# VectorE's order within a tile: xs first, the recurrence between the taps, and the gate one tile later

### What is the reference?

```python
zxbcdt = hidden_states @ in_proj_w.T              # gate z, x, B, C, dt
xBC = silu(conv(xBC) + conv_b)                    # causal, 4 taps
dt = softplus(dt + dt_bias)
xs, Adt = x * dt[..., None], A * dt
L = exp(segment_sum(Ac))                          # Ac: Adt by chunk
Gm = einsum('bcihn,bcjhn->bhcij', C, B)
Y_diag = einsum('bhcij,bcjhd->bcihd', Gm * L, xs)
states = einsum('bckhn,bhck,bckhd->bchdn', B, decay_states, xs)
states = ...                                      # S[c] = S[c-1] * decay[c] + states[c]
Y_off = einsum('bckhn,bchdn,bhck->bckhd', C, states, exp(A_cumsum))
y = Y_diag + Y_off + D * x
y = y * silu(gate)                                # then a norm by group, out_proj
```

### What does the change do?

VectorE's list in a tile becomes: xs of tile n; the gate of tile n-1 (until now POOL's); L times G; taps 0 and 1 of the next x; the recurrence; tap 2; then as before. The recurrence is eight multiply-adds of 64 columns, each from the state before, in place of five instructions of 256 columns, one of them the copy of the first state. That copy is now ScalarE's, behind the exp of `e2`, and the recurrence waits for it. ScalarE also splits the output weights before it writes the skip term.

```diff
@@ -518,7 +519,8 @@
 
             def off(n):
 
-                e.wait_ge(rec, done(5 * (n + 1)))
+                e.wait_ge(s0_ok, done(n + 1))
+                e.wait_ge(rec, done(2 * (n + 1)))
                 for b in range(BATCH):
                     for c in range(NST):
                         t = (b * CPB + c + 1) * P
...
@@ -771,7 +773,7 @@
                 a.then_inc(l_relu, 1)
 
             def decay_exps(n):
-                e.wait_ge(rec, done(5 * n))
+                e.wait_ge(rec, done(2 * n))
                 e.activation(dec[:, :, :], Ab[:, :, P - 1::P].rearrange("p h c -> p c h"), ACT.Exp).then_inc(dec_ok, 1)
                 e.wait_ge(wexp_ok, done(n + 1))
                 e.wait_ge(xsd_ok, done(n))
...
@@ -779,6 +781,12 @@
                 e.wait_ge(l_relu, done(n + 1))
                 for h in range(HPT):
                     e.activation(L[:, h, :, :], L[:, h, :, :], ACT.Exp, scale=-1.0).then_inc(l_ok, 1)
+
+            def first_state(n):
+
+                e.wait_ge(pe_st, done(n + 1))
+                e.wait_ge(pe_off, done(n))
+                e.activation(S[:, :, 0, :], pw_st[:, :, 0, :], ACT.Copy).then_inc(s0_ok, 1)
 
             def decay_start(n):
                 e.wait_ge(s_e2, 16 * HPT * (n + 1))
...
@@ -873,9 +881,10 @@
                     m, n = m0 + 1 + j, n0 + j
                     first_tap(m, g + 1)
                     split_x(m + 1)
+                    wo_split(n - 1, j - 1)
                     skip(n - 1, m - 1)
-                    wo_split(n - 1, j - 1)
                     decay_start(n - 1)
+                    first_state(n - 1)
                     tanh_x(m, n, g + 1)
                     split_z(m + 1)
                     tanh_z(m, j, g * CH)
...
@@ -886,9 +895,10 @@
                     first_tap(m, g + 1)
                 if not last:
                     split_x(m + 1)
+                wo_split(n - 1, TPG - 1)
                 skip(n - 1, m - 1)
-                wo_split(n - 1, TPG - 1)
                 decay_start(n - 1)
+                first_state(n - 1)
                 if not last:
                     tanh_x(m, n, g + 1)
                     split_z(m + 1)
...
@@ -1036,24 +1046,16 @@
                 e.wait_ge(pe_st, done(n + 1))
                 e.wait_ge(pe_off, done(n))
                 e.wait_ge(dec_ok, done(n + 1))
-                d4 = dec[:, :, :].rearrange("p (b c) h -> p b c h", b=BATCH)
-
-                def heads(t):
-                    return t.rearrange("p b (h d) -> p b h d", h=HPT)
-
-                def decayed(c, before):
-                    e.tensor_tensor(heads(S[:, :, c, :]), heads(before),
-                                    d4[:, :, c, :].unsqueeze(3).to_broadcast([P, BATCH, HPT, HD]),
-                                    ALU.mult).then_inc(rec, 1)
-
-                decayed(1, pw_st[:, :, 0, :])
-                e.tensor_copy(S[:, :, 0, :], pw_st[:, :, 0, :]).then_inc(rec, 1)
-                e.wait_ge(rec, done(5 * n + 1))
-                e.tensor_tensor(S[:, :, 1, :], S[:, :, 1, :], pw_st[:, :, 1, :], ALU.add).then_inc(rec, 1)
-                e.wait_ge(rec, done(5 * n + 3))
-                decayed(2, S[:, :, 1, :])
-                e.wait_ge(rec, done(5 * n + 4))
-                e.tensor_tensor(S[:, :, 2, :], S[:, :, 2, :], pw_st[:, :, 2, :], ALU.add).then_inc(rec, 1)
+                e.wait_ge(s0_ok, done(n + 1))
+                for c in range(1, NST):
+                    if c > 1:
+                        e.wait_ge(rec, done(2 * n + c - 1))
+                    for b in range(BATCH):
+                        for h in range(HPT):
+                            d = slice(h * HD, (h + 1) * HD)
+                            i = e.scalar_tensor_tensor(S[:, b, c, d], S[:, b, c - 1, d], dec[:, b * CPB + c, h:h + 1],
+                                                       pw_st[:, b, c, d], ALU.mult, ALU.add)
+                    i.then_inc(rec, 1)
 
             def y_direct(n):
 
...
@@ -1067,6 +1069,11 @@
                 ev = e2[:, :, :].rearrange("p (b c) n -> p b c n", b=BATCH)[:, :, 1:CPB, :]
                 e.tensor_tensor(ev.rearrange("p b c n -> p b (c n)"), ev.rearrange("p b c n -> p b (c n)"),
                                 pw_st.rearrange("p b c n -> p b (c n)"), ALU.mult).then_inc(e2_off, 1)
+
+            def gate(n, k):
+
+                e.wait_ge(y_add, done(n + 1))
+                e.tensor_tensor(y[:, ds(k, 1), :], y[:, ds(k, 1), :], yt[:, :].unsqueeze(1), ALU.mult).then_inc(y_ok, 1)
 
             def gate_last(n):
 
...
@@ -1218,26 +1225,35 @@
                 e.tensor_tensor(G[:, :, :], pw[:, :, :], triu.unsqueeze(1).to_broadcast([P, CH, P]),
                                 ALU.mult).then_inc(g_ok, 1)
                 silu_x(m0 + 1)
-                with e.Fori(1, TPG) as j:
+
+                def step(j, first=False):
                     m, n = m0 + 1 + j, n0 + j - 1
+                    x_dt(n)
+                    if not first:
+                        gate(n - 1, j - 2)
                     times_g(n, g)
-                    x_dt(n)
-                    taps_x(m)
+                    taps_x(m, (0, 1))
                     recur(n)
+                    taps_x(m, (2,))
                     silu_x(m)
                     silu_z(n + 1, j)
                     y_carried(n)
                     y_direct(n)
+
+                step(1, True)
+                with e.Fori(2, TPG) as j:
+                    step(j)
                 m, n = m0 + TPG + 1, n0 + TPG - 1
+                x_dt(n)
+                gate(n - 1, TPG - 2)
                 if last:
-                    x_dt(n)
                     x_decayed(e, n)
                 times_g(n, g)
                 if not last:
-                    x_dt(n)
-                if not last:
-                    taps_x(m)
+                    taps_x(m, (0, 1))
                 recur(n)
+                if not last:
+                    taps_x(m, (2,))
                 if last:
                     prepare_early(g)
                 y_direct(n)
...
@@ -1393,7 +1409,7 @@
                 e.tensor_tensor(w_exp[:, :, :], Ab[:, :, P - 1::P].rearrange("p h c -> p c h"), a_col[:, :, :],
                                 ALU.subtract).then_inc(wexp_ok, 1)
 
-            def gated(n, k):
+            def add_carried(n):
 
                 e.wait_ge(y_diag, done(n + 1))
                 e.wait_ge(e2_off, done(n + 1))
...
@@ -1402,8 +1418,6 @@
                 e.tensor_tensor(yk, yk, ev, ALU.add).then_inc(y_add, 1)
                 e.wait_ge(y_add, done(n + 1))
                 e.sem_inc(e2_free, 1)
-                e.wait_ge(z_ok, done(n + 1))
-                e.tensor_tensor(y[:, ds(k, 1), :], y[:, ds(k, 1), :], yt[:, :].unsqueeze(1), ALU.mult).then_inc(y_ok, 1)
 
             def ff_low_1(i, rows):
                 e.wait_ge(m_hi1, done(i + 1))
...
@@ -1442,7 +1456,7 @@
                     exponents(n)
                     low_z(m + 1)
                     low_o(n - 1, j - 1)
-                    gated(n - 1, j - 1)
+                    add_carried(n - 1)
                 m, n = m0 + TPG + 1, n0 + TPG
                 if not last:
                     x_decayed(e, n - 1)
```

More of the change, by code:

```diff
@@ L226, in build @@
         rec = sem("state_step")
+        s0_ok = sem("first_state_ready")
         gl_ok = sem("L_times_G_ready")
@@ L718, in _ @@
             for s in (h_hi_ok, wdt_hi_ok, wx_hi_ok, wz_hi_ok, wo_scaled, wo_hi_ok, dt_exp, a_exp, tap0, tap0c, th_x, th_c,
-                      th_z, l_relu, l_ok, dec_ok, wst_ok, e2_ok, y_skip, yhi_ok, yhi_early, ysq_ok, m_xhi, m_bhi, m_fhi, m_hi1, m_hi3, m_hi2, m_th, m_ghi):
+                      th_z, l_relu, l_ok, dec_ok, wst_ok, s0_ok, e2_ok, y_skip, yhi_ok, yhi_early, ysq_ok, m_xhi, m_bhi, m_fhi, m_hi1, m_hi3, m_hi2, m_th, m_ghi):
                 e.sem_inc(s, 1)
@@ L1236, in group @@
                 if not last:
-                    x_dt(n)
+                    taps_x(m, (0, 1))
+                recur(n)
                 if not last:
-                    taps_x(m)
-                recur(n)
+                    taps_x(m, (2,))
                 if last:
```

### Where does the old version spend its time?

The page is one execution under the profiler, slowest core; times in us unless marked ns, Lnnn a source line. Parts: engine busy times, 40 slices in busy tenths (PEclk is TensorE's granted clock), DMA queues, the critical chain, the costliest instruction groups (busy, mean ns, idle before and its releaser), DMA issues.

```text
span 1940.0 us, 33260 instructions
## 1 busy us (share of the span) xinstructions
PE 1792.6 (92%) x10359; PEld 1486.4 (77%) x10359; DVE 1506.6 (78%) x1505; ACT 1150.4 (59%) x2125; POOL 786.9 (41%) x696
## 2 busy tenths in 40 slices
PE   5998999899998999899989999999989998699998
PEld 4777787778877787778777877778777877578877
DVE  7888868887887868886898688886888688884444
ACT  2687737773777547773878377654777377632221
POOL 1365215541555135531664155513553165333310
PEclk8999999999999999999999999999999999899999
DMA  4334214330434033411433043403342143302210
GB/s 143 120 122 122 66 44 132 111 114 5 133 100 143 19 91 107 137 65 43 130 113 114 5 134 112 132 16 92 115 128 65 44 136 108 96 11 72 77 32 38
DMA packets 68294, 173.98 MB, mean 90 GB/s; under 512 B 9168, under 2 KB 20720, under 8 KB 60080
## 3 DMA queue, kind: packets, MB, share of 16 engines
q1 hardware_dynamic: 68272, 173.69, 29.7%
HBM read 171.04 MB, written 2.62 MB: 90 GB/s over the span
## 4 chain that ended last, share of the span: by engine, by line
PE 38%; issue 22%; DVE 15%; ACT 10%; DMA 7%; POOL 6%; DVEq 1%; SPq 1%; ACTq 1%; POOLq 0%
DMA e<-acum_scr 7%; ACT L L769 4%; PE pd L538 4%; PE pd L540 4%; PE pd L539 4%; DVE u L989 3%; PE px L439 3%; PE px L441 3%; PE px L440 3%; POOL yt L1402 3%; PE pz L439 3%; PE pz L440 3%; PE pz L441 3%; PE pw L504 2%; DVE ysum L1097 2%
## 5 line engine op out<-in xcount | busy, mean ns | idle before, releaser
L1023 DVE TENSOR_TENSOR L<-L,G 128x1024 f32<-128x1024 f32 x128 | 272.3, 2166 | 117.9 <-ACT L L781 117.9
L769 ACT ACTIVATE L<-Ab,a_col 128x128 f32<-128x128 f32 x1024 | 306.4, 390 | 13.1 <-POOL a_col L1389 8.8
L989 DVE SCALAR_TENSOR_TENSOR u<-px,convx,u 128x1022 f32<-128x1022 f32 (+2 forms) x216 | 275.3, 1274 | 19.1 <-DVE u L989 9.9
L439 PE MATMUL pz<-hT_hi,wz_hi 128*128 128x512 f32 (+1 forms) x664 | 274.2, 413 | 0.9 <-DVE u L989 0.9
L439 PE MATMUL px<-hT_hi,wx_hi 128*128 128x512 f32 (+1 forms) x664 | 267.8, 403 | 0.9 <-DVE u L989 0.8
L441 PE MATMUL pz<-hT_hi,wz_lo 128*128 128x512 f32 (+1 forms) x664 | 261.4, 394 | 0.0
L441 PE MATMUL px<-hT_hi,wx_lo 128*128 128x512 f32 (+1 forms) x664 | 261.3, 393 | 0.0
L440 PE MATMUL pz<-hT_lo,wz_hi 128*128 128x512 f32 (+1 forms) x664 | 260.2, 392 | 0.0
L440 PE MATMUL px<-hT_lo,wx_hi 128*128 128x512 f32 (+1 forms) x664 | 259.9, 391 | 0.0
L1379 POOL TENSOR_TENSOR wz_lo<-wz_raw,wz_hi 128x512 fp32r<-128x512 f32 x73 | 116.2, 1592 | 258.4 <-ACT wz_hi L730 258.4
L538 PE MATMUL pd<-wo_hi,y_hi 128*128 128x512 f32 x512 | 204.5, 399 | 2.1 <-DVE y_lo L1085 2.1
(11 more groups left out here) (167 smaller groups left out, 3798.6 us busy)
## 6 DMA issues: line engine op xcount, KB each, us to landing
Ab<-acum_scr SPq DMA_DIRECT2D x64, 1024.0 KB, 8.5
e<-acum_scr SPq DMA_DIRECT2D x128, 256.0 KB, 7.3
wx_raw<-in_wpair SPq DMA_DIRECT2D x73, 256.0 KB, 3.0
wz_raw<-in_wpair SPq DMA_DIRECT2D x73, 256.0 KB, 3.1
wo_raw<-in_wo SPq DMA_DIRECT2D x64, 256.0 KB, 2.6
wx_raw<-in_w1T SPq DMA_DIRECT2D x10, 256.0 KB, 2.9
wz_raw<-in_w3T SPq DMA_DIRECT2D x10, 256.0 KB, 2.9
wo_raw<-in_w2T SPq DMA_DIRECT2D x10, 256.0 KB, 2.9
```

Source lines behind the costliest of these rows:

```text
L439: e.matmul(ps[0:rows, b, :], w_hi[:, k, 0:rows], hT_hi[:, k, t], start=(k == 0), stop=False)
L769: a = e.activation(L[:, h, c, :], Ab[:, h, c * P:(c + 1) * P], ACT.Relu, bias=a_col[:, c, h:h + 1], scale=-1.0)
L989: e.scalar_tensor_tensor(u3[:, :, back:LEN], ps[:, :, 0:LEN - back], w(TAPS - 1 - back), u3[:, :, back:LEN], ALU.mult, ALU.add).then_inc(s ...
L1023: e.tensor_tensor(L[:, h, :, :], L[:, h, :, :], G[:, :, :], ALU.mult).then_inc(gl_ok, 1)
```

### How fast was the old version?

| | before |
|---|---|
| time, median of 3 runs | 1940.79 us (1933.47 to 1950.07) |
| span of the profiled execution | 1940.0 us |
| PE (TensorE) busy | 1792.6 us, 92% |
| DVE (VectorE) busy | 1506.6 us, 78% |
| ACT (ScalarE) busy | 1150.4 us, 59% |
| POOL busy | 786.9 us, 41% |
| DMA | 173.98 MB, mean 90 GB/s |

### Did it help?

Run time went up by 11.3%.

| | before | after |
|---|---|---|
| time, median | 1940.74 us (4 runs) | 2159.97 us (4 runs, 2152.84 to 2177.31) |
| ratio, 95% interval | | 1.1134 (1.1078 to 1.1189) |
| span of the profiled execution | 1940.0 us | 2151.0 us |
| PE / DVE / ACT / POOL busy | 1792.6 / 1506.6 / 1150.4 / 786.9 us | 1870.8 / 1491.5 / 1165.2 / 811.8 us |

The kernel is 11.3% slower, 219 us by the medians. VectorE does 15 us less than before and ScalarE 15 us more, so the time is not in more work for either. TensorE is busy for 78 us more with the same 10359 matmuls: its mean granted clock, as a share of 2.4 GHz, is 0.941, and was 0.985 (by these means some 255 us at its lower level of 1.2 GHz, and some 60 before). The page of the kernel after: the engines over 40 slices, then the chain that ended last, by engine and by line.

A forecast was written before the change was run, and what follows sets the result against it. The prediction took the loop through the e2 load to bound the kernel; 175 us in middle tiles, 26 in eighth and 12 in first tiles sum to 213, 1941 + 213 = 2154, put at 2150 us, range 2085 to 2200.

The forecast's parts named there:

- the loop that sets the tile: Middle tiles: e2 load, exp, tanh of x, y_carried, y_direct, POOL's sum yt, next e2 load; about 18 to 20 us.
- The tile that the forecast read: One middle tile before the change: copies issued at 583.87 us, exp at 595.14 after 5.97 us of idle ScalarE.
- 3.65 us a tile: Time added between e2's landing and the tanh of x: copy, eight recurrence instructions, one tap and hand-offs.
- hand-offs 0.2: Hand-offs in the lengthened loop of a tile, put at 0.2 us.
- 175 us in middle tiles: Six middle tiles in each of eight groups, 48 x 3.65 us.
- 26 in the eighth: Eighth tile of a group, same order before its last gate: about 3.2 us each, 26 us.
- 12 in the first: First tile of a group, load early: only moved tap and recurrence push the tanh, about 1.5 us each, 12 us.
- The states no longer wait for xsd: Outside the loop: with xs first, the states' wait for xsd, 92.8 us in all, goes away; e2 comes no sooner.
- L times G no longer shares its time with POOL's gate: Outside the loop: L times G, 2166 ns apiece, stops overlapping POOL's gate, for one more VectorE multiply a tile.
- the `e2` loop: The loop through the e2 load, exp, tanh of x and POOL's sum, said to set the tile at 18 to 20 us.
- the prediction's alternative: Transfers collide less, e2 lands over 3.6 us sooner than 11.3 us: about 1915 us; faster by over 1%, chance 0.03.

The follow-up runs named there:

- the third kernel: xs first and VectorE gate with the old recurrence, then L times G put back ahead of xs; 1929.22 us, ratio 0.995 against the kernel before.

### Why was the prediction right?

Forecast 2150 us (2085 to 2200), measured 2160 us. **The main cause** is that ScalarE's copy of the first state stands behind the exp of `e2`. With that, copy, recurrence and third tap all come between the landing of `e2` and the tanh of x, on the loop that sets the tile (4.44 us from exp to tanh instead of 0.96). The copy moved ahead of the exp, with all else of the change kept, took 1971.1 us (ratio 1.0177) instead of 2160.0; the recurrence part put alone on the kernel before took 2160.5 us (1.115), the whole loss.

*What sets the tile before.* The forecast read 5.97 us of ScalarE's idle time as a loop: landing, exp, tanh, silus, carried part, sum on POOL, next load. A second pass of 1.1 us behind the exp, with nothing else changed, cost 54 us (1.0263), so the loop is tight there. That is what made the sum possible: idle time whose end is followed by the loop's next step is not slack. The tile that the forecast read was an extreme one: its 11.3 us from the issue of the load to the exp and its 5.97 us of idle time are the longest of all 48 middle tiles, and the mean from issue to exp is 9.3 us. The sum used neither number, so this did no harm.

*The size of the lengthening.* Forecast 3.65 us a tile (copy 0.4, recurrence 1.75, tap 1.3, hand-offs 0.2). From exp to tanh the trace shows 0.96 us before and 4.44 after, so 3.48: copy 0.37, recurrence 1.75, tap 1.27. The eight small instructions came out as estimated together, 1.75 us. The middle tile grew by 3.2 us (18.93 to 22.15). Some of the difference is that the tanh came late in a part of the tiles already (1.2 to 3.0 us behind the exp in 9 of 48, where VectorE's taps were late), so the mean stretch grew by 3.4, not 3.48; and from the tanh to the next load it became 0.4 us shorter, from the load to the exp 0.4 us longer.

*The sum by place.* Forecast: 175 us in middle tiles, 26 in the eighth, 12 in the first, 213 in all. The traces, from exp to exp, give 129 + 18 = 147 us for the middle tiles, 33 for the eighth and 32 for the first; 212 in all. The middle was too large and the first tile much too small (forecast 1.5 us, measured 4.0). There the tanh came 1.6 us after the exp on average and comes 6.2 us after it now: in most groups the copy behind the exp also waits some 2 us for TensorE's states, which the tanh had not needed before, and the forecast had no term for that. That the total agrees to 1 us is luck; that most of it lies in middle tiles at over 3 us each is not.

*The gains outside the loop.* "The states no longer wait for xsd" was right: 92.8 us of wait became 19.4. "L times G no longer shares its time with POOL's gate" was right of the gate only: it fell from 2166 to 1809 ns and no further, since now it runs beside POOL's xsd (829 to 1763 ns) and low part of the x weights (1290 to 2035 ns). With L times G in front and the gate on VectorE it takes 1246 ns. And what the states no longer wait, TensorE waits later: 190.4 us for the recurrence, where it was 1.8 us before.

*What the forecast didn't see.* A second loop: turned x, xs, gate, L times G, taps, recurrence, carried product, projection of the next x, turned x. Before, L times G ran during the projection and was not on it. With xs first everything else of VectorE stands behind the turned x. Tested without the recurrence part, this order cost 6% (2056.0 us, 1.0601; loop 20.23 us in its trace), and with L times G back in front nothing (1929.2 us, 0.995). With the whole change kept but all three taps ahead of the recurrence the kernel took 2067.2 us, where the `e2` loop alone was expected to give 1990; the same 20.3 us from xs to xs in its trace point to this loop, but no run tested it there. In the changed kernel this loop is 18.81 us long in a tile where it is seen whole, and the other loop, 22.15 us, covers it. So the two losses don't add: 11.5% and 6% alone, 11.3% together. For the same reason the prediction's alternative, 1915 us if `e2` landed sooner, was too fast: 18.8 us a tile is what would have been left, and the run that took the copy off the loop came to 1971 us. A sooner landing wasn't seen either: from the issue of the load to the exp a middle tile took 9.3 us before and 9.7 us after.

*A rival: the clock.* TensorE's mean granted clock was 0.985 before and 0.941 after, and its matmuls were busy 78 us longer. But from the landing of `e2` to the tanh nothing waits for TensorE in a middle tile, the remainder of the tile's work became shorter (8.5 to 8.1 us), and what lies outside the stretch from the first to the last exp did not grow. With the copy alone moved the clock was 0.984 again. TensorE stood idle for 280 us of its span instead of 147, so the lower clock went with its waits; these figures leave it no part in the loss of the middle tiles.

What stays open: with the copy moved, 33 us are left over the kernel before. They lie at the group's end (82.07 us against 76.78 from a group's last exp of `e2` to the next group's first). The traces show where most of it arises: in a group's first tile TensorE's states come late, and the tanh of x, which did not need them before, now waits for states, copy, recurrence and third tap. It starts 85.3 us after the last exp of the group before, and started 78.4 us after it; xs accounts for 2.2 us of that, being later by as much already. No run tested this; the change's tap behind the recurrence alone, without the rest, was not tried with the copy moved.

### What carries over to other kernels?

Ask of each instruction that changes its engine what it stands behind in the new list: a copy of 0.37 us behind a wait for a load handed that wait to everything that reads the copy. Find every closed loop through the tile before reordering, and add up the shorter ones too: the tile is the longest of them, so one loss can hide another, and undoing one part shows the next. An order that makes an early result earlier pushes work that had run in the shadow of another engine out of it.

### What did the runs show of the hardware?

In these traces VectorE and POOL slow each other where both read SBUF only. L times G takes 2166 ns apiece in the kernel before, where POOL's gate runs beside it, 1809 in the kernel after, beside xsd and the weights' low part, and 1246 with the gate on VectorE and L times G in front, where POOL works in only some 5 of its 160 us. xsd takes 829 ns before, beside VectorE's taps, 1763 after, beside L times G, and 1217 in the third kernel, where it meets VectorE's gate and then the taps. The taps, which read PSUM and SBUF, stay at 1273 to 1277 ns in all three. The Trainium skill, page "SBUF — State Buffer", section "SBUF: two separate sides", says that a VectorE instruction with two SBUF inputs and a GpSimd instruction that reads SBUF contend for a shared port pair: the one that starts first holds it for the whole instruction, and the other waits. The traces agree in the direction (1246 to 2166 ns, and 829 to 1763 ns), and over a row of instructions both engines lose.

Eight recurrence instructions of 64 columns take 1.75 us where five of 256 took 1.99: one of 64 has a mean of 276 ns, one of 256 (another operation) about 418. The taps are the same operation as the small ones, with 1018 to 1022 columns, and take 1273 ns. By an estimate from 276 and 1273 ns a column costs about 1.04 ns, so some 210 of the 276 ns don't depend on the columns.
